# MLP: transposing x1 on VectorE in 32x32 blocks instead of on the matmul engine

## The edit

For chunks 2 to 15 TensorE no longer transposes. The sync engine loads x1 a second time, into a buffer of its own (x1_in). VectorE transposes it into x1T in sixteen instructions a chunk, two in each of steps 6 to 13; one takes 32 partitions with 512 elements each, as sixteen blocks of 32x32. In steps 14 and 15 ScalarE copies the high part from x1T and VectorE subtracts it for the low part, two blocks of D a step. GpSimd adds the bias as soon as x1 has been loaded. Chunk 1, which is transposed while chunk 0 is computed, keeps the old way, and so does chunk 0.

```diff
--- before.py
+++ after.py
@@ -54,6 +54,10 @@
 NWQ = 4
 LAG = 2
 TR_AT = 10
+
+TURN_AT = (6, 7, 8, 9, 10, 11, 12, 13)
+SPLIT_AT = 14
+Q = 32
 LN_AT = 2
 
 
@@ -205,6 +209,8 @@
         w_below = sb(mlp_stack, "w_below", [2, D])
 
         hid = sb(mlp_stack, "hid", [2, CH])
+        x1_in = sb(mlp_stack, "x1_in", [CT, D])
+        x1T = sb(mlp_stack, "x1T", [KD, CH])
 
 
 
@@ -895,6 +901,8 @@
         rstd2_ready = sem("rstd2_ready")
         normed = sem("normed")
         out_stored = sems("out_stored", 2)
+        in_loaded = sem("in_loaded")
+        turned = sem("turned")
 
         x1_view = x1_dram.rearrange("(c t p) d -> c p t d", p=P, t=CT)
         out_view = out.rearrange("b s d -> (b s) d").rearrange("(c t p) d -> c p t d", p=P, t=CT)
@@ -920,7 +928,14 @@
                 sp.wait_ge(normed, c * CT + CT)
                 sp.dma_start(out_view[c], x1[:, u]).then_inc(out_stored[u], 16)
 
+            def load_in(c):
+
+                sp.wait_ge(x1T_ready[1], c * (KD // 2))
+                sp.dma_start(x1_in[:], x1_view[c]).then_inc(in_loaded, 16)
+
             def chunk(c, k, u, first=False, last=False):
+                if not (first or last):
+                    load_in(c + 1)
                 if not first:
                     store(c - 1, 1 - u)
                 if not last:
@@ -983,7 +998,7 @@
                         up(c, u, f, first)
                     if f >= LAG and not (last and f >= KF):
                         down(c, f - LAG, first)
-                    if not last and 0 <= f - TR_AT < KD:
+                    if first and 0 <= f - TR_AT < KD:
                         transpose(c + 1, k + u, 1 - u, f - TR_AT)
                 if last:
 
@@ -1002,6 +1017,10 @@
                 act.wait_ge(t_full[d % 2], c * (KD // 2) + d // 2 + 1)
                 act.copy(x1T_hi[:, u, d, :], tr_ps[d % 2]).then_inc(t_hi_done, 1)
 
+            def high_turned(c, u, d):
+                act.wait_ge(turned, (c - 1) * 16)
+                act.copy(x1T_hi[:, u, d, :], x1T[:, d, :]).then_inc(t_hi_done, 1)
+
             def gelu(c, f, first):
                 act.wait_ge(hid_full[f % 2], c * (KF // 2) + f // 2 + 1)
                 if not first or f >= 2:
@@ -1013,17 +1032,23 @@
             def chunk(c, k, u, first=False, last=False):
                 for f in range(KF):
                     gelu(c, f, first)
-                    if not last and 0 <= f - TR_AT < KD:
+                    if first and 0 <= f - TR_AT < KD:
                         high(c + 1, 1 - u, f - TR_AT)
+                    if not (first or last) and f >= SPLIT_AT:
+                        for d in range(2 * (f - SPLIT_AT), 2 * (f - SPLIT_AT) + 2):
+                            high_turned(c + 1, 1 - u, d)
 
             chunks(act, chunk)
 
         @block.gpsimd
         def _(pool):
-            def add_bias(c, u):
-
-                for s in x1T_ready:
-                    pool.wait_ge(s, c * (KD // 2) + KD // 2)
+            def add_bias(c, k, u, first=False):
+                if first:
+
+                    for s in x1T_ready:
+                        pool.wait_ge(s, c * (KD // 2) + KD // 2)
+                else:
+                    pool.wait_ge(x1_loaded[u], (k + 1) * 16)
                 for t in range(CT):
                     pool.tensor_tensor(x1[:, u, t, :], x1[:, u, t, :], b2_row[:], ALU.add).then_inc(biased, 1)
 
@@ -1040,9 +1065,9 @@
                     for t in range(CT):
                         inv_std(c - 1, t)
                 if not last:
-                    add_bias(c + 1, 1 - u)
-
-            add_bias(0, 0)
+                    add_bias(c + 1, k + u, 1 - u, first)
+
+            add_bias(0, 0, 0, True)
             chunks(pool, chunk)
             for t in range(CT):
                 inv_std(NCH - 1, t)
@@ -1054,6 +1079,26 @@
                 dve.tensor_tensor(x1T_lo[:, u, d, :], tr_ps[d % 2], x1T_hi[:, u, d, :], ALU.subtract).then_inc(
                     x1T_ready[d % 2], 1)
 
+            def turn(c, n):
+
+
+
+                if n == 0:
+                    dve.wait_ge(in_loaded, (c - 1) * 16)
+                if n == 0:
+
+                    dve.wait_ge(t_hi_done, c * KD)
+                g, r = n // KD, n % KD
+                dve.transpose(
+                    x1T[r * Q:(r + 1) * Q].rearrange("p k (t g i) -> p t k g i", g=P // Q, i=Q)[:, :, :, g, :],
+                    x1_in[g * Q:(g + 1) * Q].rearrange("p t (k r j) -> p t k r j", r=P // Q, j=Q)[:, :, :, r, :]
+                ).then_inc(turned, 1)
+
+            def low_turned(c, u, d):
+                dve.wait_ge(t_hi_done, c * KD + d + 1)
+                dve.tensor_tensor(x1T_lo[:, u, d, :], x1T[:, d, :], x1T_hi[:, u, d, :], ALU.subtract).then_inc(
+                    x1T_ready[d % 2], 1)
+
             def split_hidden(c, f):
                 dve.wait_ge(gelu_done[f % 2], c * (KF // 2) + f // 2 + 1)
                 dve.tensor_copy(hid_hi[:, f % 4, :], hid[:, f % 2, :]).then_inc(hid_hi_done, 1)
@@ -1093,8 +1138,15 @@
                         statistics(c - 1, 1 - u, f - LN_AT)
                     if not first and 0 <= f - LN_AT - 1 < CT:
                         normalize(c - 1, 1 - u, f - LN_AT - 1)
-                    if not last and 0 <= f - TR_AT < KD:
+                    if first and 0 <= f - TR_AT < KD:
                         low(c + 1, 1 - u, f - TR_AT)
+                    if not (first or last):
+                        if f in TURN_AT:
+                            for n in range(2):
+                                turn(c + 1, 2 * TURN_AT.index(f) + n)
+                        if f >= SPLIT_AT:
+                            for d in range(2 * (f - SPLIT_AT), 2 * (f - SPLIT_AT) + 2):
+                                low_turned(c + 1, 1 - u, d)
                 for t in range(CT):
                     residual(c, u, t)
                     if last:
```

## What the kernel has to compute

```python
# B, S, D = 8, 1024, 512;  FF = 2048;  all float32
def _L0_ffn_ref(x, W1, b1, W2, b2):
    h = jnp.einsum('bsd,fd->bsf', x, _ternary(W1)) + b1
    h = jax.nn.gelu(h, approximate=False)
    return jnp.einsum('bsf,df->bsd', h, _ternary(W2)) + b2

x = L0_attn_x
x = _layernorm(x + _L0_attn_ref(x, L0_attn_W_qkv, L0_attn_b_qkv, L0_attn_W_vconv))
x = _layernorm(x + _L0_ffn_ref(x, L0_ffn_W1, L0_ffn_b1, L0_ffn_W2, L0_ffn_b2))
```

## Baseline

| | |
|---|---|
| time, median of 3 runs | 1848.12 us (1845.01 to 1851.3) |
| span of the profiled execution | 1846.3 us |
| mean granted TensorE clock | 0.992 |
| TensorE matmul busy | 1787.0 us (97%) |
| VectorE busy | 1159.4 us (63%) |
| GpSimd busy | 595.4 us (32%) |
| ScalarE busy | 488.2 us (26%) |
| chain that ended last | PE 75%, DVE 16%, DMA 3%, issue 3% |

### Profiler output for the unedited kernel

The page is one execution under the profiler, slowest core; times in us unless marked ns, Lnnn a source line. Parts: engine busy times, 40 slices in busy tenths (PEclk is TensorE's granted clock), DMA queues, the critical chain, the costliest instruction groups (busy, mean ns, idle before and its releaser), DMA issues.

```text
span 1846.3 us, 23741 instructions
## 1 busy us (share of the span) xinstructions
PE 1787.0 (97%) x8258; PEld 1475.2 (80%) x8258; DVE 1159.4 (63%) x2127; ACT 488.2 (26%) x807; POOL 595.4 (32%) x583
## 2 busy tenths in 40 slices
PE   9999999999999999989999999999999999999998
PEld 6787877878787887877788888888888888888886
DVE  3786868687796868779965445544554445544554
ACT  2232323233232323345222221222122222222121
POOL 1546546364655636365121102111121102110220
PEclk9999999999999999999999999999999999999999
DMA  7224141423315242448100111011100110011101
GB/s 248 64 77 140 57 153 63 142 68 104 94 63 151 65 142 74 129 161 280 58 23 23 46 45 45 0 45 45 45 10 35 45 45 30 16 45 45 45 1 46
DMA packets 75134, 139.24 MB, mean 75 GB/s; under 512 B 11616, under 2 KB 13920, under 8 KB 74592
## 3 DMA queue, kind: packets, MB, share of 16 engines
q1 hardware_dynamic: 75104, 138.85, 22.8%
HBM read 71.71 MB, written 33.55 MB: 57 GB/s over the span
## 4 chain that ended last, share of the span: by engine, by line
PE 75%; DVE 16%; issue 3%; DMA 3%; POOL 1%; ACT 1%; SPq 1%; DVEq 0%; POOLq 0%
PE psum L445 24%; PE psum L961 24%; PE psum L975 24%; DVE c_sum L762 2%; DMA v_prev<-zero_row 2%; DVE c_sum L766 1%; PE psum L480 1%; PE psum L946 1%; DVE rows L791 1%; DVE neg_max L757 1%; DVE rows L779 1%; DVE c_lo L771 1%; PE psum L553 1%; DVE v L727 1%; DVE w2t L236 1%
## 5 line engine op out<-in xcount | busy, mean ns | idle before, releaser
L961 PE MATMUL psum<-x1T_hi,weights 128*128 128x512 f32 x1024 | 404.4, 395 | 0.9 <-issue 0.9
L975 PE MATMUL psum<-w2t,hid_hi 128*128 128x512 f32 x1024 | 399.7, 390 | 4.7 <-DVE hid_lo L1061 4.7
L975 PE MATMUL psum<-w2t,hid_lo 128*128 128x512 f32 x1024 | 399.6, 390 | 0.0
L961 PE MATMUL psum<-x1T_lo,weights 128*128 128x512 f32 x1024 | 399.0, 390 | 0.0
L1059 DVE CAST hid_hi<-hid 128x512 fp32r<-128x512 f32 x256 | 123.1, 481 | 365.2 <-ACT hid L1010 365.2
L1010 ACT ACTIVATE hid<-psum,b_col 128x512 f32<-128x512 f32 x256 | 176.7, 690 | 657.7 <-PE psum L961 653.1
L1028 POOL TENSOR_TENSOR stage<-stage,b_row 128x512 f32<-128x512 f32 x64 | 91.3, 1458 | 474.4 <-DVE x1T_lo L1054 474.4
L975 PEld LDWEIGHTS psum<-w2t,hid_hi 128*128 128x128 f32 x1024 | 192.7, 188 | 46.1 <-issue 5.5
L975 PEld LDWEIGHTS psum<-w2t,hid_lo 128*128 128x128 f32 x1024 | 192.8, 188 | 40.2
L961 PEld LDWEIGHTS psum<-x1T_hi,weights 128*128 128x128 f32 x1024 | 192.5, 188 | 39.6 <-issue 1.3
L961 PEld LDWEIGHTS psum<-x1T_lo,weights 128*128 128x128 f32 x1024 | 192.4, 188 | 38.4
(11 more groups left out here) (89 smaller groups left out, 2752.5 us busy)
## 6 DMA issues: line engine op xcount, KB each, us to landing
rows<-x_in SPq DMA_DIRECT2D x64, 256.0 KB, 2.9
x_scratch<-rows SPq DMA_DIRECT2D x64, 256.0 KB, 2.0
stage<-x_scratch SPq DMA_DIRECT2D x16, 1024.0 KB, 5.7
out<-stage SPq DMA_DIRECT2D x15, 1024.0 KB, 4.4
stage<-xT_in SPq DMA_DIRECT2D x7, 2048.0 KB, 10.1
v_prev<-v SPq DMA_DIRECT2D x64, 224.0 KB, 2.5
v_next<-v SPq DMA_DIRECT2D x64, 224.0 KB, 2.5
stage<-w1T_in SPq DMA_DIRECT2D x4, 1024.0 KB, 8.1
```

The costliest lines, as they stand in the source:

```text
L961: mm = pe.matmul(main_ps[f % 2], w1t[:, d, f * P:(f + 1) * P], part[:, u, d, :], start=(d == 0 and part is x1T_hi), stop=(d == KD - 1 and ...
L975: mm = pe.matmul(out_ps[t], part[:, f % 4, t * P:(t + 1) * P], w2t[:, f, :], start=(f == 0 and part is hid_hi), stop=(f == KF - 1 and part ...
```

## On the chip

Run time went down by 1.4%.

The changed kernel takes 1821.86 us, median of 4 runs (1821.44 to 1822.09), against 1846.93 us for the kernel before, median of 4 runs (1845.01 to 1851.3). The ratio is 0.9861 with a 95% interval of 0.9847 to 0.9875: 25 us, or 1.4%, faster. The profiled execution spans 1819.6 us at a mean granted clock of 0.993, against 1846.3 us at 0.992 before.

The account below looks back on a forecast made before the run. The prediction took TensorE's unbroken matmul stream as the bound in the program's second half: 1848 us minus 27 us of transposes, with VectorE's added work hidden, gives 1821 us, range 1814 to 1836.

Parts of the forecast that it names:

- one bound missed by a little: VectorE's busy time per chunk in the MLP: 11 us of transposes on about 28.5 us, under 40 of 58 us.
- What a group costs: Four TensorE transposes within sixteen matmuls: 4.11 us against 3.63, so 0.48 us, 1.92 us a chunk, 27 us in all.
- What a VectorE transpose costs: Sixteen a chunk in steps 6 to 13, 0.7 us each, estimated from a 0.69 us subtraction; 11 us a chunk.
- The rival in which it runs at about a quarter of that rate: VectorE transposes at 2.5 us each: 68.5 us a chunk against 58, kernel about 1970 us; no separate chance given.
- That it is hidden: A 3.63 us step holds 1.15 us of hidden split and 1.4 us of transposes on VectorE.
- The last low parts of x1: At the chunk's end, ready 0.7 + 1.2 + 1.4 = 3.3 us after GELU 15 starts; needed by 5.2 us.
- the hidden parts are needed two steps later: Hidden activations in each chunk: TensorE takes them two steps later, so nothing waits.
- The second load of x1: The added load of x1 in each changed chunk: it has half a chunk to land.
- The bias add: GpSimd's add, beside which one subtraction took 1.66 us, now runs earlier than the chunk's end.

## Looking back

### Why the prediction was right, with one bound missed by a little

The cause of the gain: sixteen transposes a chunk left TensorE's stream in 14 of the 16 chunks, and TensorE is what sets the time of the MLP. Its matmuls follow one another without a gap, so each instruction removed shortens the kernel by its place in the row. Put back on TensorE as transposes that nobody reads, with all the rest of the change kept, they brought the time back to 1846.69 us, where the kernel before took 1847.15 and the changed one 1821.86.

- **What a group costs.** The forecast took 0.48 us for four transposes from the length of a step with them and without, 1.92 us a chunk, 27 us in all. Between the first and the last of the output stores, one a chunk, a chunk takes 59.92 us before and 58.01 us after: 1.91 us, 26.7 us in all. The medians of whole runs differ by 25 us, with an interval of 23 to 28. That the forecast of 1821 us met 1821.86 within one microsecond is in part luck: it started from 1848 us, the median of three runs, where four give 1846.93, and took off 27 us where the medians show 25. Taking the distance between starts was what made this right: the record of a transpose lasts 0.27 us, and 224 of those would have promised 60 us. With one transpose a group instead of four, the kernel before took 1826.05 us and a chunk 58.58 us, which makes 0.11 us for each. The Trainium skill ("TensorE: Matmul & The Clock Gate", Part 4: PE-mode transpose) states about 275 ns for a 128x128 transpose in one kernel's context. The trace agrees for the record of a float32 one, with 0.27 us, but what it takes from a full stream is 0.11 us.
- **What a VectorE transpose costs.** The forecast took 0.7 us for 32 partitions x 512 float32, by the subtraction of the same length. Measured: 702 ns. The rival in which it runs at about a quarter of that rate, 2.5 us each, with about 1970 us, did not come. (A full quarter of the rate would be 2.8 us each, and a still longer time.) The Trainium skill ("Vector Engine (DVE) Microarchitecture Reference", The reshape front-end and per-opcode configuration) says that the 32x32 transpose sustains one element per cycle per lane. By that rule a quarter of the rate would not be expected. The trace agrees: the transpose takes 702 ns and the subtraction of the same length 685 ns.
- **That it is hidden.** The forecast said that VectorE stays under 40 us of 58 a chunk. It is busy 210.25 us of the 300 from 1300 to 1600 us, 70% or 40.7 us a chunk, so it passed the stated bound by a little, which changes nothing for TensorE. The term that was too small is the work that VectorE had before: 28.5 us a chunk, from a stretch of 26 us, where five chunks of the kernel before give 29.9. With the VectorE transposes left out a chunk takes the same 58.01 us. The last low parts of x1, which the next chunk starts with, came 3.1 us after the last GELU of a chunk started, where 3.3 us was forecast and 5.2 us allowed. That the hidden parts are needed two steps later, so that nothing waits, held as well: at the chunk's end those of step 14, the last step but one, were ready 3.4 us before TensorE took them, and those of step 15 1.55 us. The second load of x1 lands 5.6 us after its issue and was issued 24 us before the first transpose that reads it (1518.72 to 1543.11).
- **The bias add.** The forecast had it run earlier and out of the way of the chunk's end. It did, and landed in the steps with the transposes, where it stretched one cast and one subtraction by 2.05 us together. The forecast had not looked at what it would meet there. It cost nothing, because each step has 1.00 us of VectorE's idle time to make up for it.
- **How near the edge this is.** With each VectorE transpose done twice, the kernel took 1838.28 us although VectorE was busy only 84% of the time. A step then needs 3.85 us of VectorE against 3.63 of TensorE, so that lateness adds up instead of being made good: 1.8 us over eight steps, with 2.1 us more beside GpSimd's bias add. The hidden parts of step 14 stand behind the last transposes in VectorE's queue and began 4.2 us late, more than the 3.4 us that the changed kernel has to spare there, and TensorE waited for them. The margin is the 1.00 us of a step and what is to spare at the chunk's end, and not the average.

Not tried by itself is the earlier bias add; it is only shown that it and all the other moved work make no measurable difference together (1846.69 against 1847.15 us with the transposes back on TensorE).

### What to carry to other kernels

Where one engine runs without a gap, an instruction taken off it is worth the distance between starts that it makes, and that is read from the length of a step with and without it, not from its record's duration. Moving the work to an engine that needs 5.6 times the busy time for it costs nothing if every step on the receiving engine stays shorter than the step of the one that sets the time, and if the last of it is ready when it is needed. Check this step by step, and look at what a third engine does beside it, since with 84% of its time used VectorE was already late. Even then only a part of the gain was lost: 1838.28 us against 1847.15 before.

### What the runs showed of the hardware

- A 32x32-block transpose of float32 on VectorE, 32 partitions x 512 elements, takes 702 ns. In the kernel with each transpose done twice the second of a pair, which reads and writes the same 32 partitions as the one before it, takes 660 ns (median of 224). A transpose works on 32 of the 128 partitions, so that a chunk needs sixteen of them, 11.2 us, for what costs TensorE 1.91 us.
- GpSimd's add slows some VectorE instructions and leaves others alone. In the kernel with doubled transposes it ran from 1567.63 us for 5.68 us. The cast at 1567.65 took 1.55 us and the subtraction at 1569.23 took 1.67 us, but the transposes right behind them took what they always take:

```profile
1567.65 1.55 DVE L1106 CAST hid_hi<-hid 128x512 fp32r<-128x512 f32 x1
1569.23 1.67 DVE L1108 TENSOR_TENSOR hid_lo<-hid,hid_hi 128x512 fp32r<-128x512 f32 x1
1570.93 0.70 DVE L1094 STREAM_TRANSPOSE twin<-x_in 32x512 f32<-32x512 f32 x1
1571.57 0.66 DVE L1094 STREAM_TRANSPOSE x1T<-x_in 32x512 f32<-32x512 f32 x1
```

  The Trainium skill ("GPSIMD Engine Reference", Specifications) says that GpSimd shares its SBUF interfaces with VectorE and contends with instructions in a 2-port mode or with two SBUF inputs. The trace agrees: the subtraction has two inputs and went from 0.69 to 1.67 us. That the cast, with one input and only 0.43 us against 0.69, is the 2-port case, and the transpose neither of the two, fits the page but was not tested.
